# Layer norm of the last phase: normalising twelve chunks on GpSimd instead of VectorE

## The edit

For chunks 0 to 11, GpSimd computes `hn = (x1 + nmean) * rstd` where VectorE computed `hn = (x1 - mean) * rstd`. VectorE writes `nmean = -mean` right after the variances. GpSimd's part stands in the second third of its period and waits for `nmean`, `rstd`, and for the readers of the `hn` buffer three chunks before. Chunks 12 to 15 stay as they were.

```diff
+ON_POOL = 12
...
+        nmean = [in_values([1, TPC])[:, 0, :] for s in range(2)]
...
+        nmean_ready = sem("f_nmean_ready")
...
 # gpsimd
+            def normalise(j):
+                pool.wait_ge(nmean_ready, j + 1)
+                pool.wait_ge(rstd_ready, j + 1)
+                if j >= 3:
+                    pool.wait_ge(rounded, j - 2)
+                    pool.wait_ge(hi_ready, j - 2)
+                for t in range(TPC):
+                    i = nc.gpsimd.tensor_scalar(hn[j % 3][:, t, :], x1[j % 4][:, t, :], nmean[j % 2][:, t:t + 1],
+                                                rstd[j % 4][:, t:t + 1], ALU.add, ALU.mult)
+                i.then_inc(hn_ready, 1)
+
             def unit(p, third):
 
+                if third == 1 and 0 <= p - 1 < ON_POOL:
+                    normalise(p - 1)
...
 # vector, variance(j)
                     i = nc.vector.bn_aggr(mv[j % 2][:, t, :], stats[j % 2][:, t, :])
                 i.then_inc(var_ready, 1)
+                if j < ON_POOL:
+                    dve.wait_ge(var_ready, j + 1)
+                    nc.vector.tensor_scalar(nmean[j % 2], mv[j % 2][:, :, 0], -1.0, None, ALU.mult
+                                            ).then_inc(nmean_ready, 1)
 
             def normalise(j):
+                if j < ON_POOL:
+                    return
                 dve.wait_ge(rstd_ready, j + 1)
```

## What the kernel has to compute

```python
# B, S, D = 4, 2048, 256; 16 heads of 16
def _layernorm(x, axis=-1, eps=1e-05):
    m = jnp.mean(x, axis=axis, keepdims=True)
    v = jnp.var(x, axis=axis, keepdims=True)
    return (x - m) / jnp.sqrt(v + eps)
...
x = x + attention(_layernorm(x), Wq, Wk, Wv, Wo, bo)   # causal, softmax over 2048 keys
x = x + ffn(_layernorm(x), rhs)                        # int8 matmul with a scale for each row and column
```

## Baseline

| what | before |
|---|---|
| median of 3 runs | 1652.0 us (1650.38 to 1652.75) |
| profiled execution, own time | 1652.5 us |
| its span | 1650.7 us |
| busy over the span: PE / DVE / ACT / POOL | 95% / 92% / 83% / 17% |
| 1500 to 1530 us: PE / DVE / ACT / POOL busy of 30 us | 27.20 / 26.52 / 21.42 / 0.64 us |
| 1500 to 1530 us: granted TensorE clock | 1.00 |
| 1590 to 1620 us: PE / DVE busy of 30 us, clock | 14.40 / 20.24 us, 0.74 |

### One profiled run, no edit

How to read it: one execution, slowest core, us unless ns; L and a number is a source line. 1 busy time by engine, 2 the same in 40 slices (tenths; PEclk the granted TensorE clock), 3 DMA queues, 4 the chain that set the end, 5 groups by cost and what they waited for, 6 DMA issues and landing times.

```text
span 1650.7 us, 40675 instructions
## 1 busy us (share of the span) xinstructions
PE 1562.4 (95%) x16715; PEld 623.3 (38%) x16715; DVE 1523.9 (92%) x1839; ACT 1363.3 (83%) x2659; POOL 275.4 (17%) x394
## 2 busy tenths in 40 slices
PE   5999999999999999999999999999999999999965
PEld 3555433333333333333333333333333333444433
DVE  5889989999999999999999999999999999488876
ACT  3656579999999999999999999999999999777641
POOL 3334201211112020202020202020202020100120
PEclk9999989999999999999999999999999999999986
DMA  3464301111211121212121212121212241035431
GB/s 112 149 195 141 107 23 35 35 35 34 61 47 61 47 69 47 64 45 67 47 61 48 73 37 77 34 77 36 77 29 79 46 139 34 32 107 160 146 106 62
DMA packets 105684, 118.84 MB, mean 72 GB/s; under 512 B 20696, under 2 KB 87580, under 8 KB 105500
## 3 DMA queue, kind: packets, MB, share of 16 engines
q1 hardware_dynamic: 105500, 116.25, 24.1%
HBM read 66.81 MB, written 48.76 MB: 70 GB/s over the span
## 4 chain that ended last, share of the span: by engine, by line
DVE 56%; PE 28%; ACT 1%; issue 1%; DMA 0%; SPq 0%; POOL 0%; DVEq 0%; ACTq 0%
DVE pmax L356 47%; PE psum L1155 12%; PE psum L1136 6%; DVE pblk L356 4%; PE psum L1196 3%; PE psum L264 3%; PE psum L278 2%; PE psum L283 2%; DVE V L1459 1%; DVE V L1440 1%; DVE V L1447 1%; DVE f_amax L1465 1%; ACT prob L1328 1%; PE psum L1220 1%; PE psum L1209 0%
## 5 line engine op out<-in xcount | busy, mean ns | idle before, releaser
L1328 ACT ACTIVATE prob<-psum 128x512 f32<-128x512 f32 (+1 forms) x2304 | 1180.8, 575 | 139.5 <-PE psum L1136 116.0
L356 DVE TENSOR_REDUCE pmax<-psum 128x2 f32<-128x1024 f32 (+1 forms) x960 | 1101.0, 1216 | 13.7 <-PE psum L283 7.0
L1155 PE MATMUL psum<-prob,V 128*32 128x256 f32 x8704 | 677.3, 391 | 0.0
L1136 PE MATMUL psum<-Q,K 50*128 50x512 f16 (+3 forms) x2560 | 465.9, 350 | 3.7 <-PEq L480 1.1
L1394 POOL TENSOR_SCALAR_AFFINE_SELECT prob<-prob 128x512 f32<-128x512 f32 x256 | 159.7, 636 | 1186.8 <-ACT prob L1328 1184.2
L264 PE MATMUL psum<-K,Q 48*128 48x512 f16 x1536 | 298.6, 385 | 12.6 <-DVE pmax L356 12.6
L1155 PEld LDWEIGHTS psum<-prob,V 128*32 128x32 f32 x8704 | 181.6, 108 | 294.9 <-issue 214.6
L1136 PEld LDWEIGHTS psum<-Q,K 50*128 50x128 f16 x2560 | 174.6, 94 | 251.5 <-ACT prob L1328 184.2
L264 PEld LDWEIGHTS psum<-K,Q 48*128 48x128 f16 x1536 | 74.3, 93 | 257.9 <-DVE pmax L356 209.7
L356 DVE TENSOR_REDUCE pblk<-psum 128x8 f32<-128x1024 f32 x128 | 151.8, 1219 | 5.9 <-PE psum L283 5.8
L283 PE MATMUL psum<-K,Q 48*128 48x512 f16 (+3 forms) x1024 | 128.5, 298 | 0.0
(11 more groups left out here) (122 smaller groups left out, 697.2 us busy)
## 6 DMA issues: line engine op xcount, KB each, us to landing
f_x<-in_L_attn_x SPq DMA_DIRECT2D x32, 512.0 KB, 5.2
unnormalised<-ust SPq DMA_DIRECT2D x64, 256.0 KB, 2.8
q_parts<-part SPq DMA_DIRECT2D x64, 128.0 KB
k_parts<-part SPq DMA_DIRECT2D x64, 128.0 KB
Q<-q_parts SPq DMA_DIRECT2D x128, 64.0 KB, 2.5
K<-k_parts SPq DMA_DIRECT2D x128, 64.0 KB, 2.1
out<-V SPq DMA_DIRECT2D x16, 512.0 KB, 3.3
f_rs<-inverse_sums SPq DMA_DIRECT2D x28, 256.0 KB
```

The lines of the kernel that those rows point to most:

```text
L356: nc.vector.tensor_reduce(to, of, axis=AX.X, op=ALU.max).then_inc(M.mx_free, 1)
L1136: m = nc.tensor.matmul(PS[:, SB + i % RING, at:at + n], K[it % 2][rows, pair, kb * P:(kb + 1) * P], Q[it % 2][rows, pair, (c + 1) * CH - n ...
L1155: m = nc.tensor.matmul(PS[32 * h:32 * h + 32, UB, to:to + n], V[:, it // NG * NT + kb, col:col + 32], prob[(it * NSTEP + k) % PRING][:, h, ...
L1328: nc.scalar.activation(prob[g % PRING][:, h, 0:n], PS[:, SB + i % RING, 0:n], ACT.Exp, scale=by).then_inc(exp_done, 1)
```

## Expected

The prediction took a serial loop, one turn per chunk through rstd, normalising and row maxima, to bound the overlapped stretch; 6.5 turns at 1.1 us added 7 us, giving 1659 us, range 1653 to 1667 us.

## Measured

New time over old: 1.007, so slower.

| what | before | after |
|---|---|---|
| median of the runs | 1651.8 us (1650.4 to 1652.8, 4 runs) | 1663.3 us (1660.0 to 1667.7, 4 runs) |
| ratio | | 1.007, 95% interval 1.0048 to 1.0092 |
| profiled execution, its span | 1652.5, 1650.7 us | 1660.0, 1658.1 us |
| DVE / POOL busy in the span | 1523.9 / 275.4 us | 1508.2 / 304.4 us |
| 1500 to 1530 us: PE / DVE / POOL busy | 27.20 / 26.52 / 0.64 us | 25.65 / 19.78 / 4.96 us |

The kernel is slower by 11.5 us by the medians. VectorE does 15.7 us less work, GpSimd 29.0 us more.

What follows compares the result with a forecast made beforehand.

Steps and rivals of the forecast that it cites:

- The 1.4 us of normalising taken off VectorE stood behind a wait and not before one: Overlapped stretch: VectorE idled 15.9 us for rstd ahead of normalising, so removing 1.39 us there only lengthens an idle stretch.
- The cost of a turn: Overlapped stretch, per chunk: 0.8 us slower engine, 0.1 us second hand-over, 0.2 us negative mean; about 1.1 us together.
- The loop binds for six or seven turns; in the earlier ones TensorE's own work binds, and what GpSimd does is hidden or costs little: Overlapped stretch, 1440 to 1590 us: only 6.5 turns were charged 1.1 us each; earlier turns were charged nothing.
- The sum: Whole kernel: 6.5 turns times 1.1 us gives 7 us slower, 1659 us.
- The shift of the tail: After the last copy of attention results (1592.68 us): last store, its DMAs and tail move later by the same 7 us.
- GpSimd's masks absorb the new waits: GpSimd's masks in the overlapped stretch: their lag of three steps should absorb its new waits; no cost was added.
- The strongest way to the other side: Six or seven overlapped turns: early rstd hides GpSimd's 2.2 us, VectorE gains 1.2 us each, 1644 us; faster by over 0.2%: 0.08.

## Review

### Why the prediction was right, and where a step of it missed

The forecast was 1659 us, slower by 7 us, with a range of 1653 to 1667. Measured were 1663.3 us, slower by 11.5 us.

The main cause is a longer serial link. In the stretch where the last phase is woven into the last attention iteration, one turn per chunk runs from ScalarE's inverse standard deviation over the normalising to VectorE's row maxima, its next chunk and TensorE, and back. VectorE's four operations took 1.38 us in it. GpSimd's take 2.17 us, with 0.2 us of hand-over, and the negative mean adds 0.2 us further on. The turn grew from 11.66 to 12.81 us. When the row maxima no longer waited for GpSimd (they were taken from other values, so that the whole normalising was off the turn), while GpSimd's work stayed as it was, the kernel took 1646.6 us, 5.7 us less than the kernel before; that is the number that shows it. And the turn goes with the length of the link: with the negative mean computed in all three, 1.45 us from inverse standard deviation to row maxima gave a turn of 11.90 us, 1.66 us (two tiles on each engine) gave 12.12 us, and 2.36 us (all four on GpSimd) gave 12.81 us.

Point by point:

- The 1.4 us of normalising taken off VectorE stood behind a wait and not before one, so they free nothing: right. VectorE had waited 15.9 us for the inverse standard deviation ahead of its normalising; after the change it waited 42.7 us for GpSimd ahead of the maxima, 26.8 us more, while its work fell by 15.7 us.
- The cost of a turn, forecast at 1.1 us as 0.8 for the slower engine, 0.1 for the hand-over and 0.2 for the negative mean: right for the turns between chunks 4 and 7, 1.15 us each. With the negative mean alone the turn was 11.90 us, so that part is 0.23 us.
- "The loop binds for six or seven turns; in the earlier ones TensorE's own work binds, and what GpSimd does is hidden or costs little": this step failed, in both halves. By the fifth chunk 5.2 us were lost, the next four turns cost 4.0 us (three of them 1.15 us each), and the last ones nothing on balance. With only the first four chunks on GpSimd the kernel took 1656.0 us against 1652.4 us. TensorE was indeed busy for 49.29 of the 50 us from 1440 to 1490 us before, but that left too little slack to hide a link that is 0.9 us longer. The forecast took the later stretch from the chain of waits and left out a branch of the loop: TensorE's next output projection waits for VectorE's addition of x right behind the maxima. Its waits for that were already in the trace before, 9.2 us over 8 times, and became 15.0 us over 11. In the first turn TensorE's idle time grew from 0.68 to 1.62 us, and behind it the granted clock fell to 0.55 (from 2.4 towards 1.2 GHz) where it had stayed at 1.00; the same matmuls took 5.74 us instead of 4.21. That is 1.5 of the 5.2 us.
- The sum came near by luck, because two misses cancel in part: 8.7 us in the trace of the changed kernel against 7 forecast. The medians differ by 11.5 us, the two profiled executions by 7.4 us; where the rest arises is not known. The late turns gave back what they took: the eleventh turn takes 11.84 us instead of 15.16. The forecast counted the late turns like the others. In the kernel before, GpSimd's division held up VectorE's normalising in two of them, to 3.43 and 3.73 us instead of 1.38, and the clock was low at two places (0.50 from 1555 to 1560 us, 0.66 from 1580 to 1585; the kernel after has 0.78 and 0.67). The kernels with the negative mean alone and with two tiles on each engine gave back 1.7 and 2.1 us there. How much comes from which was not tested.
- The shift of the tail: right. From the last copy of attention results to the end it is 58.0 us before and 57.7 us after.
- GpSimd's masks absorb the new waits: nothing speaks against it. With GpSimd's work in place and only the wait of the maxima gone there was no loss at all.
- The strongest way to the other side was that the inverse standard deviation comes early and GpSimd's work is hidden. It did not happen: VectorE waited for GpSimd in all twelve chunks, 2.1 us at least, and in the even turns around 1520 us GpSimd starts 0.15 us behind the inverse standard deviation.

Two operations of the same elements differ by engine: GpSimd's 558 ns against VectorE's median of 408 ns. The Trainium skill, page "GPSIMD Engine Reference", section "Engine selection", calls elementwise work with one input roughly line-rate on GpSimd and sends elementwise work to VectorE. The advice agrees with this case; the near-equality does not, since a link of four such operations was 0.8 us longer.

Split in halves, two tiles on each engine, the kernel took 1652.2 us, level with before, though its turn was 0.45 us longer: the loss was in the length of the link, not in the use of GpSimd, and the late turns covered what was left of it.

### What to carry to other kernels

Before work is moved off a busy engine, ask what stands in front of it: work behind a wait is part of a serial turn, and moving it to a slower engine adds the difference to every turn that this work's link sets, however idle that engine is. Here VectorE was 88% busy in the stretch, and still a lighter load did not help; what helped was row maxima that did not wait for the normalised rows, a probe and not a usable change, since its scales are those of other values. And count the turns on every branch of the loop, with each engine's waits, not only on the one that the chain of waits happens to follow.

### What the runs showed of the hardware

GpSimd and VectorE hold each other up. In the changed kernel a VectorE operation of 128x4 elements, 171 ns by its median, took 1641 ns at one place, until the GpSimd operation beside it ended:

```profile
1582.82 2.34 POOL L1363 TENSOR_TENSOR f_us<-f_us,f_rs 128x1024 f32<-128x1024 f32 x1
```

```profile
1583.55 1.64 DVE L1492 TENSOR_SCALAR f_scale<-f_amax 128x4 f32<-128x4 f32 x1
```

The one ends at 1585.16 us, the other at 1585.19 us. It took 1.05 us at another place, where the division ends at 1558.90 us and it at 1558.93. In the kernel before, the same division held up VectorE's four normalising operations, to 3.43 and 3.73 us instead of 1.38. The other way round, with two tiles normalised on each engine at once, GpSimd's median operation took 698 ns instead of 558. The Trainium skill, page "SBUF — State Buffer", section "Who interferes with whom", says that VectorE's `tensor_scalar` is among the operations that can need the port pair the two share, and that whichever of the two issues first then holds the pair for its whole instruction while the other blocks. The small operation that ends right behind GpSimd's agrees with that.

GpSimd's operation with two scalars took 558 ns as addition and multiplication with packed scalars, and 1222 ns as subtraction and multiplication with the first scalar in a strided tile, on the same 128x256 elements. The work of writing a negative mean, 0.23 us a turn, avoided 2.66 us in this form. Which of the two differences matters is open.

TensorE's granted clock fell to 0.55 of full speed right behind an idle time of 1.62 us in the first turn of the changed kernel, and did not after 0.68 us at the same place in the kernel before. The length of one idle time does not decide it: later in the same trace TensorE sat idle for 1.95 and 1.99 us, and the clock stayed at 1.00. What makes the difference stays open.

```profile
1508.91 0.37 PE L1197 MATMUL psum<-f_bo,f_ones 3*128 3x512 bf16 x1 [1.99 <-DVE V L1456]
```

```profile
1510.00:1515.00 5.00, 4.48 (x44) 1.90 (x42) 4.86 (x14) 3.15 (x7) 0.00 (x0) 1.00 0.00 0
```
